# Semaphore waits held by the instruction behind them, in an eight-core two-block decoder kernel

**Profiler page.** One profiled execution on the slowest core, in us unless ns is written; L12 is line 12 of the kernel. 1 busy time (PEld: TensorE's weight loads), 2 busy tenths in 40 slices (PEclk: granted clock), 3 DMA queues, 4 the chain that ended last, 5 costly groups with the idle time before them and its releaser, 6 DMA issues.

```text
span 286.1 us, 7724 instructions; the slowest of 8 cores (282.1 to 286.1 us)
## 1 busy us (share of the span) xinstructions
PE 222.1 (78%) x3004; PEld 192.3 (67%) x3004; DVE 130.7 (46%) x367; ACT 86.1 (30%) x201; POOL 31.5 (11%) x42
## 2 busy tenths in 40 slices
PE   2998999986687694797988836858894778786791
PEld 1886999965676693675878714347783658676791
DVE  3563332324914631533126641667454355475563
ACT  0003122223002000222645405462221215666660
POOL 0000100003304301000000010045202020000000
PEclk9988988889799688555599965669997555999798
DMA  6999769992000000000006800000000000000000
GB/s 158 297 306 268 270 145 218 284 193 45 5 2 5 3 2 0 2 3 0 2 0 206 347 0 0 0 3 5 2 2 2 0 1 0 2 0 5 0 11 9
DMA packets 4995, 20.08 MB, mean 70 GB/s; under 512 B 480, under 2 KB 1376, under 8 KB 4576
## 3 DMA queue, kind: packets, MB, share of 16 engines
q1 hardware_dynamic: 4816, 19.45, 23.8%
q10 hardware_dynamic: 144, 0.13, 0.1%
HBM read 19.45 MB, written 0.13 MB: 68 GB/s over the span
## 4 chain that ended last, share of the span: by engine, by line
PE 61%; DVE 13%; issue 9%; ACT 8%; POOL 5%; DMA 2%; DVEq 1%; POOLq 0%; ACTq 0%
PE front L352 11%; PE front L380 7%; PE front L343 6%; PE back L1257 4%; POOL o_sb L494 3%; PE back L680 2%; PE back L641 2%; DMA x_inT<-in_xT 2%; PE back L698 1%; PE front L623 1%; PE front L369 1%; DVE q_sb L1393 1%; DVE res L887 1%; PE front L680 1%; PE back L651 1%
## 5 line engine op out<-in xcount | busy, mean ns | idle before, releaser
L352 PE MATMUL front<-x_inT,wqkv_sb 128*64 128x128 f32 x512 | 32.9, 298 | 1.0 <-DVE ksum L442 1.0
L352 PEld LDWEIGHTS front<-x_inT,wqkv_sb 128*64 128x64 f32 x512 | 32.2, 152 | 2.0 <-issue 1.8
L343 PE MATMUL front<-x_inT,wqkv_sb 128*128 128x256 f32 x64 | 18.0, 454 | 5.6 <-DMA x_inT<-in_xT 5.6
L1257 PE MATMUL back<-xT,v_sb 128*128 128x128 f32 x120 | 21.0, 320 | 1.7 <-ACT q_sb L1316 0.8
L380 PE MATMUL front<-wqkv_sb,o_sb 64*64 64x128 f32 x512 | 19.2, 320 | 3.4 <-POOL o_sb L494 3.4
L511 POOL TENSOR_TENSOR mv<-mv,mhalf 128x1 f32<-128x1 f32 x12 | 6.6, 549 | 136.5 <-DVE mv L507 136.5
L380 PEld LDWEIGHTS front<-wqkv_sb,o_sb 64*64 64x64 f32 x512 | 18.5, 165 | 4.4 <-issue 4.4
L1257 PEld LDWEIGHTS back<-xT,v_sb 128*128 128x128 f32 x120 | 18.3, 228 | 3.1 <-issue 2.9
L343 PEld LDWEIGHTS front<-x_inT,wqkv_sb 128*128 128x128 f32 x64 | 14.8, 233 | 8.3 <-issue 5.6
L447 DVE SCALAR_TENSOR_TENSOR q_sb<-front,ksum 128x1024 f32<-128x1024 f32 x8 | 9.8, 1224 | 22.4 <-PE front L352 22.4
L403 ACT ACTIVATE v_sb<-front 128x1024 f32<-128x1024 f32 x8 | 8.4, 1051 | 22.1 <-PE front L352 22.0
(11 more groups left out here) (357 smaller groups left out, 433.6 us busy)
## 6 DMA issues: line engine op xcount, KB each, us to landing
wqkv_sb<-in_w_qkv SPq DMA_DIRECT2D x4, 1024.0 KB, 15.6
wqkv_sb<-in_w_o SPq DMA_DIRECT2D x8, 512.0 KB, 7.6
v_sb<-in_g_w SPq DMA_DIRECT2D x1, 3840.0 KB, 14.6
wqkv_sb<-in_w_qkv SPq DMA_DIRECT2D x8, 256.0 KB, 6.4
wqkv_sb<-in_f_w SPq DMA_DIRECT2D x1, 2048.0 KB, 14.9
small_sb<-in_small SPq DMA_DIRECT2D x1, 1519.0 KB, 25.5
small_sb<-in_small SPq DMA_DIRECT2D x1, 836.0 KB, 22.6
x_inT<-in_xT ACTq DMA_DIRECT2D x1, 128.0 KB, 4.3
```

The costliest lines, as they stand in the source:

```text
L343: mm = nc.tensor.matmul(fb[m % 4][:, k * S:(k + 1) * S], wqkv_sb[:, 0, (2 * m + k) * P:(2 * m + k + 1) * P], x_inT[:, :], start=True, stop ...
L352: mm = nc.tensor.matmul(double[half * HALF:(half + 1) * HALF, i // 4, (i % 4) * P:(i % 4 + 1) * P], wqkv_sb[:, w, (8 * m + i) * HA:(8 * m ...
L1257: mm = nc.tensor.matmul(hidden_bank(t, e, w)[:, tile(kf)], g_sb[:, w, a:a + P], xT[:, tile(t)], start=True, stop=True)
```

**Starting point.**

| | us |
|---|---|
| time, median of 3 runs | 291.23 (290.53 to 291.9) |
| span of the profiled execution, slowest core | 286.1 |
| spans of the 8 cores | 282.1 to 286.1 |
| busy PE / PEld / DVE / ACT / POOL in that span | 222.1 / 192.3 / 130.7 / 86.1 / 31.5 |
| mean granted TensorE clock, die 0 / die 1 | 0.816 / 0.817 |
| instructions | 7724 |

**Reference program.**

```python
x = ln(x + attn0(x))          # per token: 64 heads of 64, relu(q), relu(k); kv = k^T v over heads, divided by q . sum(k)
x = ln(x + xattn0(x, ctx))    # 16 heads of 8, softmax over 256 context tokens
x = ln(x + ffn0(x))           # 8 experts 128-256-128 with relu, top 2 by gate logits
x = ln(x + delta(x))          # causal convolution, silu, gated delta rule (4 heads), gated norm, output product
x = ln(x + prefix(ctx, x))    # q * (kv + cumsum(kv)) / cumsum(k), with elu + 1
x = ln(x + ffn1(x))           # 8 experts + 1 shared expert of double width, silu(h1 * h3), top 2 by softmax
```

**Change tried.** Where a `wait_ge` stands directly in front of an instruction, it is taken out and attached to that instruction as `_wait_ge`, in the programs of TensorE, ScalarE, VectorE and GpSimd. An instruction holds one wait; of several waits in a row the last is held and the others stay instructions of their own. In `chain` the wait is no longer emitted by the helper: the next operation holds it where it has none of its own and is written next to it; elsewhere the separate wait is written out (18 places in the source). 104 lines of the source now have a held wait. Waits that stand ahead of a loop or an `if` stay as they were. No operation is added, left out or moved.

```diff
-        def chained(eng, name):
-            count = [0]
+        def chained(name):
             def chain(ins):
-                count[0] += 1
+                chain.count += 1
                 ins.then_inc(sem[name], 1)
-                eng.wait_ge(sem[name], count[0])
+            chain.count = 0
             return chain
...
         def stats_dve(chain, t):
             chain(nc.vector.bn_stats(stat[:, t, :], res[:, t, :]))
-            chain(nc.vector.bn_aggr(mv[:, t, :], stat[:, t, :]))
-            nc.vector.tensor_scalar(mv[:, t, 1:2], mv[:, t, 1:2], LN_EPS, None, ALU.add).then_inc(tsem["var"][t], 1)
+            chain(nc.vector.bn_aggr(mv[:, t, :], stat[:, t, :])._wait_ge(sem["dve_chain"], chain.count))
+            nc.vector.tensor_scalar(mv[:, t, 1:2], mv[:, t, 1:2], LN_EPS, None, ALU.add)._wait_ge(sem["dve_chain"], chain.count).then_inc(tsem["var"][t], 1)
...
         def turn_pe(pe, t, count, bank):
-            pe.wait_ge(tsem["normed"][t], count)
-            nc.tensor.transpose(bank, res[:, t, :], ident).then_inc(tsem["xT_psum"][t], 1)
+            nc.tensor.transpose(bank, res[:, t, :], ident)._wait_ge(tsem["normed"][t], count).then_inc(tsem["xT_psum"][t], 1)
...
             yield "proj"
-            act.wait_ge(sem["conv_done"], 1)
-            nc.scalar.activation(d_s[:, 0, :], d_c[:, 0, :], ACT.Silu, bias=c("d_cb")[:, 0:1]).then_inc(sem["silu_done"], 1)
-            act.wait_ge(sem["gates_in"], 1)
-            nc.scalar.activation(d_sm[:, 3, :, 0:HD], d_sm[:, 3, :, 0:HD], ACT.Exp).then_inc(sem["gates_exp"], 1)
+            nc.scalar.activation(d_s[:, 0, :], d_c[:, 0, :], ACT.Silu, bias=c("d_cb")[:, 0:1])._wait_ge(sem["conv_done"], 1).then_inc(sem["silu_done"], 1)
+            nc.scalar.activation(d_sm[:, 3, :, 0:HD], d_sm[:, 3, :, 0:HD], ACT.Exp)._wait_ge(sem["gates_in"], 1).then_inc(sem["gates_exp"], 1)
...
             chain(nc.vector.tensor_scalar(d_c[:, a, :], bank[:, 0:S], w[:, 1:2], None, ALU.mult))
+            nc.vector.wait_ge(sem["dve_chain"], chain.count)
             for j in (0, 2, 3):
                 to, of = slice(max(1 - j, 0), S - max(j - 1, 0)), slice(max(j - 1, 0), S - max(1 - j, 0))
                 ins = nc.vector.scalar_tensor_tensor(d_c[:, a, to], bank[:, of], w[:, j:j + 1], d_c[:, a, to], ALU.mult, ALU.add)
                 if j < CONV - 1:
                     chain(ins)
+                    nc.vector.wait_ge(sem["dve_chain"], chain.count)
```

More of the change, by code:

```diff
@@ L413, in f_act @@
                 elif kind == "wo":
-                    act.wait_ge(sem["front_filled"], n + 1)
-                    nc.scalar.activation(osum[:, :, :], double[:, :, 0:D], ACT.Copy).then_inc(sem["front_act_drained"], 1)
+                    nc.scalar.activation(osum[:, :, :], double[:, :, 0:D], ACT.Copy)._wait_ge(sem["front_filled"], n + 1).then_inc(sem["front_act_drained"], 1)
                 yield kind
@@ L538, in x_pe @@
             yield "values"
-            pe.wait_ge(sem["keys_ready"], 1)
-            nc.tensor.matmul(bb[1][:, 0:S], c("p_wk"), ctxT[:, :], start=True, stop=True)
+            nc.tensor.matmul(bb[1][:, 0:S], c("p_wk"), ctxT[:, :], start=True, stop=True)._wait_ge(sem["keys_ready"], 1)
             nc.tensor.matmul(bb[1][:, S:2 * S], c("p_wv"), ctxT[:, :], start=True, stop=True).then_inc(sem["pkv_psum"], 1)
@@ L544, in x_pe @@
             pe.wait_ge(sem["small_loaded"], 16)
-            pe.wait_ge(sem["keys_ready"], 1)
-            nc.tensor.matmul(bb[2][:, 0:P], c("d_wsoT")[:, 0:P], c("d_wtop"), start=True, stop=True)
+            nc.tensor.matmul(bb[2][:, 0:P], c("d_wsoT")[:, 0:P], c("d_wtop"), start=True, stop=True)._wait_ge(sem["keys_ready"], 1)
             nc.tensor.matmul(bb[2][0:VD - P, P:2 * P], c("d_wsoT")[:, P:VD], c("d_wtop"), start=True,
@@ L559, in x_act @@
             yield "values"
[L560 to L563, removed]
+            nc.scalar.activation(p_t[:, :], p_t[:, :], ACT.Exp)._wait_ge(sem["pkv_clipped"], 1).then_inc(sem["pkv_exp"], 1)
+            nc.scalar.activation(neg_a[:, :], c("d_alog"), ACT.Exp)._wait_ge(sem["small_loaded"], 16).then_inc(sem["alog_exp"], 1)
             yield "prefix"
@@ L735, in c_act @@
                 if e == 2:
-                    act.wait_ge(tsem["shifted"][t], 1)
-                    nc.scalar.activation(gate[:, t, 3, :], gate[:, t, 3, :], ACT.Exp).then_inc(tsem["shifted_exp"][t], 1)
+                    nc.scalar.activation(gate[:, t, 3, :], gate[:, t, 3, :], ACT.Exp)._wait_ge(tsem["shifted"][t], 1).then_inc(tsem["shifted_exp"][t], 1)
                 if e < E:
@@ L749, in c_act @@
                 if e == 4:
-                    act.wait_ge(tsem["gate_psum"][t], 2)
-                    nc.scalar.activation(combT[:, tile(t)], cb[3][0:E, 2 * P:3 * P], ACT.Copy).then_inc(tsem["combT_ready"][t], 1)
+                    nc.scalar.activation(combT[:, tile(t)], cb[3][0:E, 2 * P:3 * P], ACT.Copy)._wait_ge(tsem["gate_psum"][t], 2).then_inc(tsem["combT_ready"][t], 1)
                 yield "expert"
@@ L785, in c_dve @@
             nc.vector.tensor_tensor(att[:, t], values[:, :, 0:DX], rden[:, t, :].unsqueeze(2).to_broadcast([P, HX, DX]),
-                                    ALU.mult).then_inc(tsem["cross_dve"][t], 1)
+                                    ALU.mult)._wait_ge(sem["dve_chain"], chain.count).then_inc(tsem["cross_dve"][t], 1)
             yield "unturn"
@@ L789, in c_dve @@
             dve.wait_ge(tsem["cross_psum"][t], 6)
-            dve.wait_ge(tsem["biased"][t], 1)
-            chain(nc.vector.tensor_tensor(res[:, t, :], cb[2][:, P:2 * P], res[:, t, :], ALU.add))
+            chain(nc.vector.tensor_tensor(res[:, t, :], cb[2][:, P:2 * P], res[:, t, :], ALU.add)._wait_ge(tsem["biased"][t], 1))
+            nc.vector.wait_ge(sem["dve_chain"], chain.count)
             yield "back"
@@ L799, in c_dve @@
                 if e == 0:
-                    dve.wait_ge(tsem["gate_psum"][t], 1)
-                    chain(nc.vector.tensor_tensor(gate[:, t, 0, :], cb[3][:, P:P + E], c("f_bg"), ALU.add))
+                    chain(nc.vector.tensor_tensor(gate[:, t, 0, :], cb[3][:, P:P + E], c("f_bg"), ALU.add)._wait_ge(tsem["gate_psum"][t], 1))
+                    nc.vector.wait_ge(sem["dve_chain"], chain.count)
                     top2_dve(dve, chain, t, 0, 1)
@@ L847, in top2_dve @@
             chain(nc.vector.max(mx8[:, t, :], src))
[L848 to L849 removed]
+            chain(nc.vector.tensor_copy(rep8[:, t, 0:2], mx8[:, t, 0:2])._wait_ge(sem["dve_chain"], chain.count))
+            nc.vector.match_replace(gate[:, t, 1, :], rep8[:, t, :], src, -BIG)._wait_ge(sem["dve_chain"], chain.count)
             nc.vector.tensor_scalar(gate[:, t, 3, :], src, mx8[:, t, 0:1], None, ALU.subtract).then_inc(tsem["shifted"][t], 1)
[L851 to L852 removed]
+            chain(nc.vector.tensor_tensor(gate[:, t, 2, :], gate[:, t, 1, :], src, ALU.not_equal)._wait_ge(tsem["shifted"][t], shift))
+            nc.vector.wait_ge(sem["dve_chain"], chain.count)
         def top2_rest_dve(dve, chain, t, shift):
[L855 to L856 removed]
+            chain(nc.vector.tensor_tensor(gate[:, t, 4, :], gate[:, t, 3, :], gate[:, t, 2, :], ALU.mult)._wait_ge(tsem["shifted_exp"][t], shift))
+            nc.vector.wait_ge(sem["dve_chain"], chain.count)
             share_dve(chain, t, 4, 4)
@@ L863, in share_dve @@
             chain(nc.vector.tensor_reduce(total, gate[:, t, src, :], AX.X, ALU.add))
-            chain(nc.vector.reciprocal(total, total))
-            ins = nc.vector.tensor_scalar(gate[:, t, dst, :], gate[:, t, src, :], total, None, ALU.mult)
+            chain(nc.vector.reciprocal(total, total)._wait_ge(sem["dve_chain"], chain.count))
+            ins = nc.vector.tensor_scalar(gate[:, t, dst, :], gate[:, t, src, :], total, None, ALU.mult)._wait_ge(sem["dve_chain"], chain.count)
             if dst == 4:
@@ L984, in s_pe @@
             if t == 0:
-                pe.wait_ge(sem["kh_ready"], 1)
                 nc.tensor.matmul(bank[3][:, 0:VD], d_kh.rearrange("p h d -> p (h d)"), d_u.rearrange("p h v -> p (h v)"),
-                                 start=True, stop=True).then_inc(sem["st_psum"], 1)
+                                 start=True, stop=True)._wait_ge(sem["kh_ready"], 1).then_inc(sem["st_psum"], 1)
             for h in range(HD):
@@ L994, in s_pe @@
                 pe.wait_ge(sem["st_ready"], 1)
-                pe.wait_ge(tsem["prep_act"][1], 2)
-                nc.tensor.matmul(bank[2][:, 0:VD], d_kqT[:, 1, 2, :], d_st, start=True, stop=True)
+                nc.tensor.matmul(bank[2][:, 0:VD], d_kqT[:, 1, 2, :], d_st, start=True, stop=True)._wait_ge(tsem["prep_act"][1], 2)
                 nc.tensor.matmul(bank[2][:, VD:2 * VD], d_kqT[:, 1, 1, :], d_st, start=True,
@@ L1051, in d_dve @@
             yield "proj"
-            dve.wait_ge(sem["kqv_psum"], 1)
             chain(nc.vector.tensor_tensor(d_sm[:, 1], fb[1][:, 0:NT * 2 * HD].rearrange("p (t k) -> p t k", t=NT),
```

(39 more changed lines are left out.)

209 lines of the change are left out of this document (71 added, 138 removed).

**Effect.** The edit saved 4.5% of the run time.

The changed kernel takes 279.63 us (median) against 291.56 us for the kernel before on the same chip; ratio 0.9554, with a 95% interval of 0.9485 to 0.9624.

A forecast was written before the change was run, and what follows sets the result against it. TensorE was taken to bound the kernel up to about 115 us, then the engine-to-engine chain; 3.0 us of waits plus 2.0 us of table loads off 291.2 us, partly filled by other work, gave 286.4 us, between 283.0 and 290.0 us.

The forecast's parts named there:

- TensorE busy nearly all the time up to 115 us, little to gain there: Start of the kernel to about 115 us: TensorE nearly always busy, so a shorter hand-over gives little; no gain counted.
- Each converted wait on the chain gives 0.05 us: Chain behind about 115 us: an operation already in the engine and holding its wait saves 0.05 of 0.06 us.
- 60 converted waits on the path: Chain behind 115 us: about 14 converted pieces counted between 163 and 190 us, 60 estimated for 170 us, giving 3.0 us.
- Table loads, 2.0 us: ScalarE at L1004 and L1006: two 1.28 us loads run while ACT is idle; 2.56 us possible, 2.0 counted.
- the other loads on the chain had waits that stay or were long met: Remaining ScalarE table loads on the chain: their ACTIVATEs' waits stay or were long met, so no gain counted.
- A held wait could release later: At the 60 hops: held waits release some 0.05 us later, table loads stay, giving 294.2 us; chance of slower 0.03.
- Nothing besides waits and table loads in the sum: Whole kernel: only 3.0 us of waits and 2.0 us of loads summed; other work fills part of what is freed.

**Why the prediction named the right mechanisms and missed the size.**

The main cause of the measured gain (ratio 0.9554, about 13 us of 291.6) is that an operation that holds its wait starts sooner once it is released (0.02 us behind the operation before it on VectorE, instead of 0.09 us), and that a table load in front of it has already run. It is not that there are fewer instructions: the changed kernel with a long-met wait added ahead of each of the 104 places, 7724 instructions as before the change, took 277.22 us, ratio 0.9528.

In the profiles the stretch from the third group of output products of the first attention (at 65 us in both kernels) to the end of the span went from 219.7 to 207.9 us (medians of the 8 cores), 11.8 us. Of these an estimated 5.9 us are shorter hand-overs, 3.5 us are table loads, and about 2.4 us are left over. The forecast had 3.0, 2.0 and 0. All three terms were too small, the first by most. (The forecast of 286.4 us lies 4.8 us below 291.2: its sum of 5.0 us less 0.2 us for work that fills the freed time.)

The hand-overs are counted in hops. A hop is a step of the chain of waits of the kernel before, from an operation to the one that it releases; those are counted whose released operation has a separate wait less in the changed kernel, on any engine, steps from TensorE to TensorE left out. Behind 65 us there are 94 (median of the 8 cores), and the 81 of them in which the operation follows within 0.4 us in both kernels got 0.063 us shorter on average: 94 x 0.063 = 5.9 us, an estimate.

**TensorE busy nearly all the time up to 115 us, little to gain there: the second held in the main, the first only up to 57 us.** On the slowest core of the kernel before, TensorE was busy 41.05 of the 42 us from 15 to 57 us, 41.94 of the 58 us from there to 115 us, and 129.71 of the 171.1 us behind that. In the changed kernel it was 1.5 us earlier at 112 us, and 11.2 us earlier at the last matmuls. The 1.4 us gained between 65 and 112 us, for which the sum had nothing, fit the 19 shortened hops there.

**Each converted wait on the chain gives 0.05 us: right in kind, too small.** Two dependent VectorE operations stood 0.09 us apart, of which 0.02 us was the wait instruction and 0.04 us the start of what followed; now 0.02 us. (The other 0.03 us lay ahead of the wait instruction.) VectorE to GpSimd went from 0.13 to 0.07 us, TensorE to ScalarE from 0.08 to 0.02 us, VectorE to TensorE from 0.14 to 0.04 us. So 0.06 to 0.10 us each where single hops are read off, and 0.063 us on average over the chain. No run shows what it is inside the engine that makes a held wait shorter.

**60 converted waits on the path: the step that failed most.** It was drawn from one stretch of 27 us, in which 14 were counted, and taken to 170 us. Hop by hop, that stretch has 19 on the core that was read, the part behind 115 us 75 and the part behind 65 us 94 (medians of the cores). With 0.063 us each the forecast's 3.0 us should have been about 4.7 us behind 115 us, and 5.9 us together with the stretch from 65 to 115 us that it left at nothing. Taking the count from the chain of the changed kernel would have misled the other way: its pieces show 113 separate waits fewer, but it passes over 7 and 14 us of work without following it.

**Table loads, 2.0 us: mis-sized, and one claim wrong.** That the load runs ahead of a held wait was right, and it was discounted to 2.0 us in case it did not. Held alone, the three ScalarE waits in front of table loads cut the stretch from the `xT` copy to the Ln of the delta rule from 9.22 to 6.54 us: 2.68 us, both loads whole and 0.12 us of hand-over. The prediction also said that the other loads on the chain had waits that stay or were long met. The load of the prefix attention's Exp was neither: its wait is converted, and it was on the chain. The Exp started 1.37 us behind its input before, and 0.03 us (tile 0) and 0.44 us (tile 1) after. Tile 1's share, about 0.9 us, was on the path: in the chain of the kernel before, it is this line, with what ScalarE did next,

```profile
248.05 0.08 ACT L1300
...
248.36 0.99 issue
249.35 0.31 ACT o_sb L1300
```

where the load (1.28 us from 248.05 us on, by the timeline) shows only as 0.08 us, because pieces of the queue and "issue" were laid over it. A search of the chain for 1.28 us pieces misses it; the list of ScalarE's instructions by line shows the two loads of L1300 with 3.0 us of idle time ahead of them. Together 2 x 1.28 + 0.93 = 3.5 us. The changed kernel with these three waits made separate again gives the same by its stages: `xT` copy to Ln 2.52 us longer than in the changed kernel, the Exp again 1.37 us behind its input. Its time (281.87 us, ratio 0.9673, 0.9536 to 0.981) is 1.2% or 3.5 us worse, which is not clear of the noise.

**A held wait could release later: did not happen.** The hand-overs named above all got shorter. Met waits added ahead cost at most about 1 us: with them the stretch behind 65 us took 209.0 us instead of 207.9 us.

**Nothing besides waits and table loads in the sum: about 2 us came from elsewhere.** The clock of the first 60 us is not the cause: the profile of the changed kernel had a granted clock of 1.0 from 15 to 57 us where the one before had 0.84, and was 4.8 us ahead at 58 us, but only 0.1 us ahead at 65 us. The clock behind that does matter. From the power on GpSimd in the last norm ahead of the delta rule (162.7 us before, 161.6 us after) to the end of the span:

| cores | us | mean granted clock |
|---|---|---|
| before, four cores | 122.0 to 122.2 | 0.76 to 0.77 |
| before, three cores | 120.1 to 120.2 | 0.78 to 0.80 |
| before, one core | 118.9 | 0.81 |
| after, four cores | 112.7 to 112.9 | 0.80 |
| after, four cores | 110.6 to 111.0 | 0.84 |

The medians differ by 9.3 us. Cores at about 0.80 on both sides differ by 6 to 7.5 us, so an estimated 2 to 3 us come with the faster matmuls and not with the waits. The median granted clock here was 0.77 before and 0.82 in the changed kernel, 0.82 with the met waits added to it, and 0.79 with only the norm's waits held. Whether shorter hand-overs bring the higher clock about was not tested.

Open: how the gain splits between the parts to better than about 1%. The 9 places of norms and table loads alone gave 0.9749, the other 95 alone 0.9776; their product, 0.953, agrees with 0.9554. Behind 65 us of the profiles the parts add up to less than the whole: 5.9 us with the 9 places, 3.1 us with the other 95, 11.8 us with all. The norms alone gave 0.995 (0.9898 to 1.0001). The price of a hop was nearly the same in all of them, 0.062 to 0.068 us, so what does not add up is not the price of a wait. No run separated the engines from each other.

**What to carry to other kernels.**

On a path of short dependent operations, let each operation hold its wait: here it gave 0.06 to 0.10 us at a hand-over and brought two table loads of 1.28 us out of the path whole. Where an operation needs two waits, let the one that comes last be the held one; a met one ahead of it costs next to nothing (7724 instructions ran as fast as 7421, within 1%). To size such a change, count the converted waits on the whole chain of the kernel before, not in one stretch, and list the table loads with the idle time ahead of them, since the chain can hide a load behind queue pieces. Do not compare the counts of two chains before looking for long "issue" pieces in either. When two profiles differ, compare cores with a like granted clock in the stretch that matters, not only at its start.

**What the runs showed of the hardware that was not expected.**

Faster matmuls early on were not kept. With a granted clock of 1.0 from 15 to 57 us, 0.84 in the kernel before, the cores of the changed kernel reached the output products of the first attention at 57.3 to 60.8 us instead of 62.6 to 64.0 us, and there TensorE stood still for 2.8 to 6.4 us with no releaser in the profile. In the chain of the kernel after:

```profile
59.98 1.66 PE front L368 x99
61.65 6.40 issue
68.05 0.73 PE front L368 x15
```

TensorE and DMA in that stretch, the kernel before and then the one after (us, busy time and count of each engine, granted clock, DMA share, GB/s):

```profile
15.00:57.00 42.00, 41.05 (x528) 38.53 (x528) 15.40 (x19) 9.01 (x9) 0.73 (x1) 0.84 0.88 249
57.00:70.00 13.00, 9.20 (x259) 7.88 (x259) 5.43 (x12) 3.71 (x8) 2.49 (x1) 0.93 0.64 135
```

```profile
15.00:57.00 42.00, 38.30 (x555) 35.62 (x554) 16.18 (x19) 8.41 (x8) 0.72 (x1) 1.00 1.01 248
57.00:70.00 13.00, 5.32 (x169) 4.51 (x167) 2.52 (x7) 3.02 (x7) 0.00 (x0) 0.88 0.71 148
```

The stop appears with only the 9 waits of norms and table loads held and a clock of 1.0 as well (2.6 to 6.2 us), and on two cores of the changed kernel with met waits added, at 0.89, while the other six cores of that run, at 0.87 to 0.89, have none: held waits alone do not bring it. On the slowest core of the changed kernel a 16 KB packet of the queue that the profile lists as q8 instruction starts at 65.38 us and takes 1.28 us, and TensorE goes on 1.39 us behind its end. From 57 to 65 us the core's DMA engines are busy for 0.97 of the time, with weights for `wqkv_sb`. In all 18 of these stops (8 cores, 8 cores and 2 cores of the three kernels) TensorE goes on 1.3 to 1.6 us behind the end of such a packet. Whether it waited for that packet was not tested.
